# The distance stage: products alternate between batches, norms from the variance, statistics per quarter, distances sent SBUF to SBUF

### What is the reference?

```python
def _layernorm(x, axis=-1, eps=1e-05):
    m = jnp.mean(x, axis=axis, keepdims=True)
    v = jnp.var(x, axis=axis, keepdims=True)
    return (x - m) / jnp.sqrt(v + eps)

def _pairwise_euclidean(a, b):
    aa = jnp.sum(a * a, axis=-1)[:, None]
    bb = jnp.sum(b * b, axis=-1)[None, :]
    ab = a @ b.T
    return jnp.sqrt(jnp.maximum(aa + bb - 2.0 * ab, 0.0))

def _align_one(small, large):
    D = _pairwise_euclidean(small, large)
    R = _dtw_cost(D)          # R[i,j] = D[i,j] + min(R[i-1,j], R[i,j-1], R[i-1,j-1])
    ...                       # backtrack, and a scatter-add of rows of small

x = x + _align(ctx_1024, _layernorm(x))       # per batch
x = x + _mamba2(_layernorm(x), ...)
x = x + _ffn(_layernorm(x), ...)              # 8 experts, top 2, and a shared one
```

### Which lines change?

The two batches of a tile alternate in the products, and the waits for the context norms stand between the products and the norm products. The row norm of a normalised row is worked out as 256 x variance x (1 / spread) squared, on VectorE, once per quarter, in place of a ScalarE square with a sum for each tile. Means, variances and spreads are computed for a quarter of `x` at a time: the first before the loop, the others after tiles 0, 4 and 8. Each tile's distances go by four transfers from `ds` in SBUF into `Dk` in SBUF; the tensor in HBM and the 16 transfers back are gone, and VectorE waits for all 64 transfers before the first step. The hardware loops over tiles are written out. The order of the first loads changes: the third and fourth quarter of `x` are loaded inside the loop.

```diff
-            def ahead(engine, fetch, finish):
-                def tiles(it, last=False):
-                    for k in range(CR):
-                        n = it * CR + k
-                        if not (last and k == CR - 1):
-                            fetch(n + 1, (k + 1) % CR, it + (k + 1) // CR)
-                        finish(n, k)
-                fetch(0, 0, 0)
-                tiles(0)
-                with engine.Fori(1, a_it - 1) as it:
-                    tiles(it)
-                tiles(a_it - 1, last=True)
+            def ahead(fetch, finish, between):
+                fetch(0)
+                for n in range(NT):
+                    if n + 1 < NT:
+                        fetch(n + 1)
+                    finish(n)
+                    between(n)
...
 # SyncE
-                    def store(n, par):
-                        wait(sp, a_root, n + 1)
-                        sp.dma_start(dist_rows[bass.ds(n * P, P), :], ds[:, par, :]).then_inc(dist_out[par], 16)
-                    for q in range(4):
-                        tokens(q)
-                        if q == 0:
-                            load(0, 0, 0)
-                    for k in range(1, CR):
-                        load(k, k, 0)
...
-                    for par in range(2):
-                        sp.wait_ge(dist_out[par], 16 * NT // 2)
-                    sp.wait_ge(s_const, 1)
-                    quarter = T // 4
-                    for q in range(4):
+                    def store(n):
+                        sp.wait_ge(a_root, n + 1)
                         for g in range(BLOCKS):
-                            sp.dma_start(Dk[32 * g:32 * g + 32, CHUNK * g + quarter * q:CHUNK * g + quarter * q + quarter, :],
-                                         dist[:, quarter * q:quarter * q + quarter, BI * g:BI * g + BI]
-                                         ).then_inc(dist_in[q], 16)
+                            sp.dma_start(Dk[32 * g + PAIR * n:32 * g + PAIR * n + PAIR, CHUNK * g:CHUNK * g + T, :],
+                                         ds[:, n % 2, BI * g:BI * g + BI]).then_inc(dist_out[n % 2], 16)
+                    tokens(0)
+                    load(0)
+                    load(1)
+                    tokens(1)
+                    load(2)
+                    load(3)
+                    for n in range(NT):
+                        if n + CR < NT:
+                            load(n + CR)
+                        if n in (1, 5):
+                            tokens(n // 4 + 2)
+                        store(n)
...
 # VectorE
+                    def tile_stats(q):
+                        t = range(QT * q, QT * q + QT)
+                        v.wait_ge(s_x[q], 16)
+                        for i in t:
+                            ins = v.bn_stats(bn_a[:, i, :], X[:, i, :])
+                        ch.link(ins)
+                        for i in t:
+                            ins = v.bn_aggr(mv_a[:, i, :], bn_a[:, i, :])
+                        ins.then_inc(a_norm, 1)
+                    def tile_scales(q):
+                        t = slice(QT * q, QT * q + QT)
+                        v.wait_ge(a_sd, q + 1)
+                        ch.link(v.reciprocal(rs_a[:, t], sd_a[:, t]))
+                        ch.link(v.tensor_tensor(bb[:, t], rs_a[:, t], rs_a[:, t], ALU.mult))
+                        ch.link(v.scalar_tensor_tensor(bb[:, t], mv_a[:, t, 1], float(D), bb[:, t], ALU.mult, ALU.mult))
...
+                    def between(n):
+                        q = n // 4 + 1
+                        if q < 4 and n % 4 == 0:
+                            tile_stats(q)
+                        if q < 4 and n % 4 == 1:
+                            tile_scales(q)
...
+                    for par in range(2):
+                        v.wait_ge(dist_out[par], 16 * BLOCKS * (NT // 2))
                     v.wait_ge(s_const, 1)
...
 # ScalarE, per tile
-                        act.wait_ge(a_rows_t, n + 1)
-                        wait(act, a_sq, n)
-                        act.activation(sq[:, :], xn[:, par, :], ACT.Square, accum_out=bb[:, bass.ds(n, 1)]).then_inc(a_sq, 1)
...
 # TensorE, per tile
                         pe.wait_ge(act_done, n + 1)
-                        pe.wait_ge(a_aa, n + 1)
-                        pe.wait_ge(a_aa_act, n + 1)
                         wait(pe, a_clamp, n - 1)
                         for b in range(PAIR):
                             pe.wait_ge(a_c[b], n + 1)
-                            q = slice(T * b, T * b + T)
-                            for c in range(KC):
+                        for c in range(KC):
+                            for b in range(PAIR):
+                                q = slice(T * b, T * b + T)
                                 pe.matmul(bank[4 + par][q, 0:S], lhsT=xt[:, par, c, q], rhs=ct_t[:, par, b, c, :],
                                           start=(c == 0), stop=False)
-                            for h in range(2):
-                                mm = pe.matmul(bank[4 + par][q, P * h:P * h + P],
+                        pe.wait_ge(a_aa, n + 1)
+                        pe.wait_ge(a_aa_act, n + 1)
+                        for h in range(2):
+                            for b in range(PAIR):
+                                mm = pe.matmul(bank[4 + par][T * b:T * b + T, P * h:P * h + P],
                                                lhsT=aa[:, k, b, h:h + 1].broadcast_to([P, T]), rhs=ident[:, :],
                                                start=False, stop=(h == 1))
                         mm.then_inc(a_mm, 1)
```

More of the change, by code:

```diff
@@ L74, in perceiver @@
     ctx_tiles = ctx_rows.rearrange("b (h p) d -> p b h d", p=P)
-    dist = nc.dram_tensor("distances", (NB, T, S), F32, kind="Internal").ap()
     w_low = nc.dram_tensor("w_low", (CT, P, 2, KC, P), F32, kind="Internal").ap()
@@ L80, in perceiver @@
     e_lower = nc.dram_tensor("e_lower", (E + 1, P, 2, D), F32, kind="Internal").ap()
-    dist_rows = dist.rearrange("b j i -> (b j) i")
     with ExitStack() as ctx:
@@ L154, in perceiver @@
         a_mm = sem("a_mm")
-        a_sq = sem("a_sq")
         a_clamp = sem("a_clamp")
@@ L163, in perceiver @@
         w_lower = sem("w_lower")
-        dist_in = [sem(f"dist_in{q}") for q in range(4)]
         b_scan = sem("b_scan")
@@ L213, in perceiver @@
             xn = tb("a_xn", [P, 2, D])
-            sq = tb("a_sqj", [P, D])
             sqd = tb("a_sqd", [P, 2 * PAIR, D])
@@ L271, in total @@
                 return sum(count(k) for k in range(i % ring, i + 1, ring))
-            a_it = NT // CR
-            def ahead(engine, fetch, finish):
-                def tiles(it, last=False):
-                    for k in range(CR):
-                        n = it * CR + k
-                        if not (last and k == CR - 1):
-                            fetch(n + 1, (k + 1) % CR, it + (k + 1) // CR)
-                        finish(n, k)
-                fetch(0, 0, 0)
-                tiles(0)
-                with engine.Fori(1, a_it - 1) as it:
-                    tiles(it)
-                tiles(a_it - 1, last=True)
-            def stores_before(n, par):
-                return (n - par) * 8
+            QT = NT // 4
+            def ahead(fetch, finish, between):
[5 more added lines that the diff above has]
+                    between(n)
             with nc.Block() as block:
@@ L357, in tokens, with load @@
                         sp.dma_start(X[:, t, :], x_rows[:, t, :]).then_inc(s_x[q], 16)
[L359 to L364, removed]
+                    def load(n):
+                        k = n % CR
+                        if n >= CR:
+                            sp.wait_ge(a_mm, n - CR + 1)
+                        sp.dma_start(cr[:, k], ctx_tiles[:, n * PAIR:n * PAIR + PAIR]).then_inc(ctx_in[k], 16)
                     def weights():
@@ L388, in weights @@
                         return n
-                    def store(n, par):
-                        wait(sp, a_root, n + 1)
-                        sp.dma_start(dist_rows[bass.ds(n * P, P), :], ds[:, par, :]).then_inc(dist_out[par], 16)
-                    for q in range(4):
-                        tokens(q)
-                        if q == 0:
-                            load(0, 0, 0)
-                    for k in range(1, CR):
-                        load(k, k, 0)
[L402 to L407, removed]
-                    for par in range(2):
-                        sp.wait_ge(dist_out[par], 16 * NT // 2)
-                    sp.wait_ge(s_const, 1)
-                    quarter = T // 4
-                    for q in range(4):
-                        for g in range(BLOCKS):
-                            sp.dma_start(Dk[32 * g:32 * g + 32, CHUNK * g + quarter * q:CHUNK * g + quarter * q + quarter, :],
-                                         dist[:, quarter * q:quarter * q + quarter, BI * g:BI * g + BI]
-                                         ).then_inc(dist_in[q], 16)
+                    def store(n):
```

(83 more changed lines are left out.)

### What did one profiled run look like?

One profiled execution on the slowest core, in us unless ns is written; L12 is line 12 of the kernel. 1 busy time (PEld: TensorE's weight loads), 2 busy tenths in 40 slices (PEclk: granted clock), 3 DMA queues, 4 the chain that ended last, 5 costly groups with the idle time before them and its releaser, 6 DMA issues.

```text
span 968.6 us, 16698 instructions
## 1 busy us (share of the span) xinstructions
PE 734.4 (76%) x5582; PEld 589.0 (61%) x5582; DVE 727.8 (75%) x1692; ACT 350.1 (36%) x634; POOL 473.7 (49%) x395
## 2 busy tenths in 40 slices
PE   4990000000799999997999989889998987999897
PEld 3770000000577887786888768668886776888676
DVE  5555999999669887739888755898884669888634
ACT  3662111000044444334444414444441354444223
POOL 3003324000027998215799812459993135999513
PEclk9996555555989999879999988999998799999989
DMA  5549857100621111014111201321110011111002
GB/s 182 182 146 226 222 128 244 55 14 0 230 75 45 45 44 67 1 34 151 45 45 45 67 3 34 120 66 45 45 59 22 23 44 55 45 45 67 1 23 66
DMA packets 79459, 73.92 MB, mean 76 GB/s; under 512 B 23177, under 2 KB 62098, under 8 KB 79250
## 3 DMA queue, kind: packets, MB, share of 16 engines
q1 hardware_dynamic: 62018, 57.21, 19.7%
q10 hardware_dynamic: 17360, 15.63, 5.2%
HBM read 58.48 MB, written 13.11 MB: 74 GB/s over the span
## 4 chain that ended last, share of the span: by engine, by line
PE 54%; issue 8%; DVE 8%; POOL 2%; DMA 1%; ACT 1%; SPq 0%; DVEq 0%; POOLq 0%; ACTq 0%
PE bank L941 12%; PE bank L889 8%; PE bank L890 8%; PE bank L891 8%; PE bank L995 4%; PE bank L967 3%; PE bank L980 2%; DVE d_acc L1366 2%; PE bank L204 2%; PE bank L1073 1%; DVE X L1472 1%; PE bank L914 1%; PE bank L1078 1%; PE bank L1075 1%; PE bank L1074 1%
## 5 line engine op out<-in xcount | busy, mean ns | idle before, releaser
L1366 DVE SCALAR_TENSOR_TENSOR d_acc<-bank,cw,d_acc 128x504 f32<-128x504 f32 (+2 forms) x192 | 140.9, 734 | 57.8 <-ACT d_acc L1135 53.1
L204 PE MATMUL bank<-w_in,later 128*128 128x512 f32 x178 | 49.0, 420 | 167.1 <-DVE junk L581 167.1
L204 PEld LDWEIGHTS bank<-w_in,later 128*128 128x128 f32 x178 | 34.7, 200 | 176.9 <-issue 169.3
L1254 POOL TENSOR_TENSOR d_hh_low<-d_th,d_hh_up 128x256 fp32r<-128x256 f32 x72 | 52.0, 744 | 182.8 <-ACT d_th L1190 182.8
L1207 POOL TENSOR_TENSOR d_steps<-d_da_s,tri 128x1024 fp32r<-128x1024 f32 x64 | 126.3, 1976 | 29.1 <-DVE d_da_s L1338 29.1
L941 PE MATMUL bank<-w_out,d_yg 128*128 128x256 f32 x512 | 131.7, 403 | 2.3 <-POOL d_yg L1227 2.3
L889 PE MATMUL bank<-d_XT,w_in 128*128 128x512 f32 x264 | 119.2, 451 | 11.4 <-DVE d_acc L1366 11.2
L1218 POOL TENSOR_TENSOR d_M<-d_decay,d_G 128x512 f32<-128x512 f32 x64 | 97.0, 1516 | 33.9 <-DVE d_G L1411 18.7
L941 PEld LDWEIGHTS bank<-w_out,d_yg 128*128 128x128 f32 x512 | 95.6, 196 | 20.4 <-POOL d_yg L1227 3.5
L890 PE MATMUL bank<-d_XT_low,w_in 128*128 128x512 f32 x264 | 107.9, 409 | 0.0
L891 PE MATMUL bank<-d_XT,d_w_tile 128*128 128x512 f32 x256 | 103.0, 402 | 0.0
(11 more groups left out here) (209 smaller groups left out, 1687.0 us busy)
## 6 DMA issues: line engine op xcount, KB each, us to landing
cr<-in_ctx_dram SPq DMA_DIRECT2D x32, 512.0 KB, 4.7
d_w_tile<-w_low SPq DMA_DIRECT2D x64, 256.0 KB, 2.6
d_e_tile<-e_lower SPq DMA_DIRECT2D x36, 256.0 KB, 2.6
cr<-in_L_attn_W_in_dram ACTq DMA_DIRECT2D x16, 256.0 KB, 5.6
w_low<-cr ACTq DMA_DIRECT2D x16, 256.0 KB, 5.1
e_upper<-cr ACTq DMA_DIRECT2D x9, 256.0 KB, 2.1
e_lower<-cr ACTq DMA_DIRECT2D x9, 256.0 KB, 2.6
w_e<-e_upper SPq DMA_DIRECT2D x1, 2304.0 KB, 12.0
```

The lines of the kernel that those rows point to most:

```text
L204: pe.matmul(p_y1[:, :], lhsT=later[:, :], rhs=w_in[:, 0, 0:512], start=True, stop=True)
L1366: ins = v.scalar_tensor_tensor(a, p_x[:, :].rearrange(AL, t=T)[:, :, 0:T - back], cw[:, c, k:k + 1], a, ALU.mult, ALU.add)
```

### How long did it take before?

| | us |
|---|---|
| median of 3 runs | 969.42 (966.76 to 970.11) |
| span of the profiled execution | 968.6 |
| first context transpose on TensorE | 6.13 |
| first normalisation on VectorE | 15.20 |
| first step of the dynamic programming on VectorE | 83.95 |
| granted clock share, 33 to 51 us | 1.00 |
| granted clock share, 100 to 185 us | 0.50 |

### What happened to the run time?

New time over old: 1.042, so slower.

The changed kernel takes 1007.75 us (median of 4 runs, 1003.51 to 1008.32) against 968.09 us for the kernel before (median of 4 runs, the three of the table above and one more). The ratio is 1.042, with a 95% interval of 1.038 to 1.045: it is 4% slower, where a gain of 2% was forecast. The profiled execution spans 1001.8 us, 33 us above the one of before; it is the fastest of the four runs, and the three others took 3.8 to 4.8 us longer.

A forecast was written before the change was run, and what follows sets the result against it. TensorE was taken to bound the distance loop at 3.6 us a tile, with everything behind it hanging on VectorE. Loop 9, start 7.5 and end 4 us sum to 20.5 us saved, so 949 us, between 940 and 960.

The forecast's parts named there:

- a shorter loop over the 16 tiles: Distance loop: a tile falls from 3.6 to 2.9 us, less 2 us for the statistics; 9 us won.
- an earlier start: Before the loop: the first normalisation starts near 7.5 us instead of 15.20, no longer waiting for all of x; 7.5 us won.
- sending the distances straight to their place: End of the distance stage: one transfer instead of two cuts VectorE's idle 8.98 us to about 5; 4 us won.
- more small transfers beside the loads: Distance loop: the stores, with VectorE's statistics, were why a tile was taken at 2.9 us instead of 2.7.
- choke the DMA engines or the queue that also brings the context: Distance loop, the way to a loss: 64 transfers in 256-byte pieces make a tile 5 us, 980 us total; slower 0.04.
- Alternating products of the two batches: TensorE in the distance loop: pairing like with like takes 1.45 us a tile instead of 2.36; a tile falls to 2.7.

### Why was the prediction wrong?

The kernel was forecast at 949 us and took 1007.75: a gain of 9 us was expected from a shorter loop over the 16 tiles, 7.5 us from an earlier start, and 4 us from sending the distances straight to their place. The parts of this, one by one:

- The main cause is the distances' way from SBUF to SBUF. Each of the 64 transfers ends in two partitions, 64 pieces of 256 bytes in each, and by its closing packets only two of the 16 DMA engines serve it. The queue's records hold 448 of these: 16 for each of the 20 loads and two for each of the 64. With 16 for every transfer, as when the 64 transfers went to 128 partitions of a scratch tile, it is 1344, and that kernel took 961.67 us. With this way undone, through HBM as before, and the rest of the change kept, the kernel took 952.66 us, 18 us less than before the change. And in two kernels that differ only in which batches each transfer reads, so that its source falls into 2 x 64 rows in the one and can be read as 128 in the other, two closing packets to a transfer instead of 16 go with 38.1 us over the 64 transfers (995.63 against 957.54 us, one run each).
- The step that failed was the price of these transfers. The prediction took them for "more small transfers beside the loads" and allowed 0.2 us a tile at most (2.9 instead of 2.7), worked out from nothing. In the changed kernel four of them hold the queue for 5.42 us and the context load for 0.81 more, without a gap, and a tile takes 6.4 us (79.46 to 85.83 us, from one square root to the next). Where only distances move, the rate is 36 GB/s, a piece of 256 bytes every 7 ns, so every 14 ns for each of two engines; a piece of 1024 bytes takes 46 ns (median of the records). If the two share a tile's 512 pieces evenly, 256 each, and each also has a sixteenth of the context load's 512, which is 32, that makes 3.6 + 1.5 = 5.1 us a tile, an estimate; how the pieces are shared out the records do not show. A kernel whose transfers also have two closing packets each, but read two batches of `x` from HBM that are not neighbours and write to 128 partitions, took 5.2 us a tile. In the changed kernel 1.3 us more go by; in some 0.9 us of a tile the DMA engines move only 18 to 20 GB/s, as if one of the two worked alone. Between the context loads the mean busy share of the 16 engines is 0.1 to 0.2 (82 to 88.3 us), as if the other 14 stood idle; from 30 to 45 us the mean share is 0.34, where before the change it was 0.55.
- The prediction named this very way to a loss, transfers that "choke the DMA engines or the queue that also brings the context", with 5 us a tile and 980 us, and gave all outcomes slower than before a chance of 0.04. The mechanism was right and the chance far too small. The two partitions of each transfer were named there, but no time was worked out from them. Its sizes were too mild as well: the loop grew by 32.8 us and not by 22, and the end of the stage, which it still counted as 4 us won, lost 11.4.
- The gain of 4 us at the end of the stage, for one transfer instead of two, became a loss of 11.4: VectorE waits 20.41 us behind the last clamp instead of 8.98, since about three tiles' transfers are still queued, and ScalarE can take the last root only at 105.92 us. Right behind it ScalarE's queue starts four loads of weights (105.95 us), and the distances get slower beside them: 988 pieces of 256 bytes start from 99 to 107 us, but only 732 from there to the last at 120.3. At the pace before, these would have taken 5.9 us instead of 13.3; so some 7 us of the wait, an estimate, go with the weights that move at the same time. Even with 16 closing packets each, to 128 partitions of a scratch tile, the 64 transfers left a wait of 8.20 us.

The account of the first step of the dynamic programming, which comes at 121.34 us instead of 83.95: the start gives back 6.8 us, the loop from the first normalisation to the last clamp takes 92.6 us instead of 59.8, and the wait behind it 11.4 us more; -6.8 + 32.8 + 11.4 = 37.4 us. From that step to the end the kernel takes 880.5 us against 884.7 before, so that the span grows by 33.2 us; what makes it 4.2 us shorter was not looked into.

Three shapes were measured: two partitions on the side that is written and 128 on the side that is read had two closing packets to a transfer (the change), 2 x 64 rows that do not follow on, read into 128 partitions, had two as well, and 128 on both sides had 16. Why the number goes with the shape no run shows.

The other two parts of the sum held:

- Alternating products of the two batches. Forecast: 1.45 us for a tile's products instead of 2.36, since the two halves of the array work side by side, and 9 us for the loop, with 2 us taken off for the statistics. Measured with the distances through HBM: the old order of the products costs 11.7 us (964.34 against 952.66), 0.73 us a tile, and a tile without statistics takes 2.7 us, so this part came out somewhat better than forecast. That the two halves work side by side is seen in the times: eight products of both batches take 0.92 us in the changed kernel (19.94 to 20.86 us), where four of one batch took 0.92 before.
- The earlier start. Forecast 7.5 us; the first normalisation moved from 15.20 to 8.36 us, 6.8 us. With the old order of the products and the distances through HBM, the loop is as long as before the change and lies 6.6 us earlier. Both parts together were forecast at 16.5 us, and the kernel with only the transfers undone gained 17.9 (952.66 against 970.57 us).

Left open: why a tile takes 6.4 us in the change and 5.2 us with the transfers from HBM into 128 partitions, which have two closing packets each as well; both the reading from SBUF and the writing into two partitions differ. Whether transfers on another engine's queue would have spared the context loads was not tried.

### What carries over to other kernels?

Before a transfer is costed by its bytes and pieces, look at what stands in front on each side: with 2 on one side and 128 on the other a transfer had two closing packets instead of 16 and moved at some 36 GB/s, and the context load behind four of them stood 5.42 us in the queue. A detour through HBM in transfers of 128 rows and of 32 partitions was 55 us faster here (952.66 against 1007.75 us) than the direct way into two partitions. And when a change bundles several edits, put back one at a time: the order of the products (11.7 us) and the earlier start (about 6) were good and hidden by the one that was not.

### What did the runs show of the hardware?

- The number of closing packets, read here as that of the DMA engines, did not go with the written shape of a transfer alone: those that read 2 x 64 rows of neighbouring batches from HBM had 16 each (1344, 320 of them the loads'), and with batches that are not neighbours two each (448), with the same bytes and pieces.
- The difference shows in the queue that issues: SyncE's four issues for a tile took 1.93 us with 16 closing packets to a transfer and 4.35 us with two, for these two kernels. Even with 16, an issue from SBUF to SBUF took 0.6 us and one from HBM to SBUF 0.48 us, so 64 of them, 39 and 31 us, filled much of the queue.
- VectorE's normalisation (128x256, mean and scale per partition) took 3.60 us instead of 0.41 while GpSimd filled 32x4096 elements, which took 3.50 us; both ended within 0.2 us of each other. The timelines of GpSimd and of VectorE, of the run that sent the distances to a scratch tile of 128 partitions and filled `Dk` with a constant:

```profile
10.83 3.50 POOL L316 MEMSET Dk<- 32x4096 f32 x1
```

```profile
10.89 3.60 DVE L435 TENSOR_SCALAR a_xn<-X,mv_a,rs_a 128x256 f32<-128x256 f32 x1
```

  The squares did not show it: beside a later fill of the same size, those of 128x256 kept their 0.42 us, while the normalisation behind them took 1.67 us and ended at 24.40 us, just behind the fill's end at 24.25.

```profile
20.74 3.51 POOL L316 MEMSET Dk<- 32x4096 f32 x1
```

```profile
22.38 0.42 DVE L448 CUSTOM_DVE_ANT_0 a_sqd<-cr 128x256 f32<-128x256 f32 x1
...
22.73 1.67 DVE L435 TENSOR_SCALAR a_xn<-X,mv_a,rs_a 128x256 f32<-128x256 f32 x1
```

- With TensorE waiting for context, its mean granted clock was 0.64 of full speed between 30 and 45 us, where it was 1.00 before. In the changed kernel it was 1.00 up to 22 us and 0.96 from 22 to 24 us, while TensorE stood in its first wait for context (2.98 us), and 0.50 from 24 to 30 us, where eight transposes took 1.97 us instead of 1.09. The lower clock came behind the first wait and did not make the waits: even at half the clock a tile's work took 5.15 us (24.45 to 29.60 us), less than the 6.4 us of a tile, and SyncE's queue had no gap in which it waited for TensorE.
